# A graph convolution's node table stored in eight pieces under the folds, and the sessions' picks made within layer 0

**Profile.** The page is one execution under the profiler, slowest core; times in us unless marked ns, Lnnn a source line. Parts: engine busy times, 40 slices in busy tenths (PEclk is TensorE's granted clock), DMA queues, the critical chain, the costliest instruction groups (busy, mean ns, idle before and its releaser), DMA issues.

```text
span 11910.1 us, 127526 instructions
## 1 busy us (share of the span) xinstructions
PE 6493.5 (55%) x33706; PEld 5660.0 (48%) x33706; DVE 7822.0 (66%) x18015; ACT 1290.2 (11%) x1188; POOL 7657.7 (64%) x8024
## 2 busy tenths in 40 slices
PE   3012555556555555555455555555555555554667
PEld 3012555555555555555445555555555555552333
DVE  9999999988995555555555555555555555555433
ACT  2433222222220000000000000000000000003223
POOL 0002777777777777777667777777777777774342
PEclk9855777777777777777777777777777777776888
DMA  0000222222222222222322222222222222226887
GB/s 19 0 0 26 54 55 54 53 53 53 54 62 54 54 54 54 54 53 54 90 75 58 59 58 59 58 59 58 58 59 58 59 58 55 54 54 114 182 172 209
DMA packets 801633, 763.19 MB, mean 64 GB/s; under 512 B 520739, under 2 KB 634020, under 8 KB 801190
## 3 DMA queue, kind: packets, MB, share of 16 engines
q0 software_dynamic: 256512, 525.85, 20.0%
q1 hardware_dynamic: 543202, 229.23, 6.8%
q10 hardware_dynamic: 1732, 5.87, 0.1%
HBM read 562.34 MB, written 198.00 MB: 64 GB/s over the span
## 4 chain that ended last, share of the span: by engine, by line
POOL 39%; issue 20%; PE 15%; DMA 14%; DVE 10%; SPq 1%; ACT 1%; POOLq 0%; DVEq 0%; ACTq 0%
POOL room L538 39%; PE banks L639 12%; DMA room<-h_table,edges 5%; DMA room<-in_emb,edges 5%; DMA out_scores<-room 4%; PE banks L718 2%; DVE table L1136 2%; DVE table L1133 2%; DVE table L1167 1%; DVE table L1170 1%; DVE table L1155 1%; SPq L460 1%; DVE room L1406 1%; DVE room L1408 1%; PE banks L581 0%
## 5 line engine op out<-in xcount | busy, mean ns | idle before, releaser
L639 PE MATMUL banks<-room 128*128 128x128 f32 x30464 | 5526.0, 356 | 4164.2 <-DMA room<-h_table,edges 2089.6
L639 PEld LDWEIGHTS banks<-room 128*128 128x128 f32 x30464 | 5093.2, 261 | 4596.5 <-DMA room<-in_emb,edges 1995.4
L1259 DVE TENSOR_TENSOR table<-table,banks 128x256 f32 x7616 | 3138.4, 412 | 3377.7 <-PE banks L639 3350.9
L538 POOL DMA_INDIRECT room<-in_emb,edges x3808 | 3637.4, 955 | 2264.1 <-DMA tile_place<-tile_places 1103.9
L538 POOL DMA_INDIRECT room<-h_table,edges x3808 | 3620.8, 951 | 1234.8 <-issue 1045.8
L1234 DVE TENSOR_SCALAR room<-row_f,edges 128x256 f32<-128x256 f32 x7616 | 3160.4, 415 | 3.4 <-DMA tile_place<-tile_places 3.3
L561 POOL DMA_INDIRECT room<-g_table,room x400 | 398.3, 996 | 603.2 <-PE banks L700 408.6
L718 PE MATMUL banks<-table,room 128*128 (+1 forms) x1184 | 627.3, 683 | 275.8 <-ACT room L933 226.8
L896 ACT ACTIVATE room<-table 128x896 f32 (+1 forms) x42 | 39.8, 949 | 4791.4 <-DVE table L1259 4782.9
L718 PEld LDWEIGHTS banks<-table,room 128*128 128x128 f32 x1184 | 245.3, 217 | 616.4 <-issue 577.7
L602 PE MATMUL banks<-ident,table 128*128 128x128 f32 x208 | 48.3, 421 | 779.3 <-DVE table L1139 772.6
(11 more groups left out here) (182 smaller groups left out, 2770.6 us busy)
## 6 DMA issues: line engine op xcount, KB each, us to landing
out_scores<-room SPq DMA_DIRECT2D x288, 512.0 KB, 2.7
room<-in_emb,edges POOLq DMA_INDIRECT x3808
room<-h_table,edges POOLq DMA_INDIRECT x3808, 2.5
h_table<-table SPq DMA_DIRECT2D x1, 18816.0 KB, 67.9
room<-in_emb SPq DMA_DIRECT2D x98, 192.0 KB, 2.6
g_table<-table SPq DMA_DIRECT2D x1, 18816.0 KB, 67.9
edges<-sorted_edges SPq DMA_DIRECT2D x952, 12.0 KB
tile_place<-tile_places SPq DMA_DIRECT2D x952, 0.0 KB
```

Source lines behind the costliest of these rows:

```text
L538: pool.indirect_dma_start(rows[:, q % 4 * QUARTER + t, :], None, source, bass.IndirectOffsetOnAxis(edges[q // 2][:, at:at + 1], 0),).then_ ...
L639: last = pe.matmul(product_ps(q, t)[:, h * DIM:(h + 1) * DIM], places[:, (q % 2) * QUARTER + t, h * P:(h + 1) * P], rows[:, q % 4 * QUARTE ...
L1259: dve.tensor_tensor(into, into, product_ps(q, t), ALU.add).then_inc(folds[y] if t < QUARTER - 1 else folded[y][q % 4], 1)
```

**Old kernel.**

| | us |
|---|---|
| median of 3 runs | 11939.9 (11938.62 to 11941.83) |
| profiled execution, its own time | 11911.91 |
| span of its profile | 11910.1 |
| GpSimd (POOL) busy | 7657.7 (64%) |
| VectorE (DVE) busy | 7822.0 (66%) |
| TensorE (PE) busy | 6493.5 (55%) |
| ScalarE (ACT) busy | 1290.2 (11%) |
| mean granted TensorE clock | 0.769 |

**Task.**

```python
def _global_item_conv(emb, rows, cols, vals, layers):      # 37501 nodes x 128, 450000 edges, layers = 2
    h = emb; acc = emb
    for _ in range(layers):
        h = segment_sum(vals[:, None] * h[cols], rows, num_segments=n)
        acc = acc + h
    return acc / (layers + 1)

g = _global_item_conv(item_emb, adj_indices[0], adj_indices[1], adj_values, 2)
hidden = g[items]                                          # 1024 sessions x 50 items
seq_hidden = take_along_axis(hidden, alias_inputs[:, :, None], axis=1)
sess = seq_hidden.sum(axis=1)
q, k, v = sess @ Wq.T + bq, seq_hidden @ Wk.T + bk, seq_hidden @ Wv.T + bv
w = softmax(einsum('bd,bld->bl', q, k) / sqrt(128))
select = 12.0 * normalize(einsum('bl,bld->bd', w, v))
scores = select @ normalize(g).T                           # 1024 x 37501
```

**Patch.** ScalarE instead of SyncE stores the table, in both layers, by eight DMAs of 34 to 38 blocks, in the order in which set two ends with the bins. For each piece but the last, VectorE counts on the chip how many tiles of set two have a key below the piece's end (seven compares and seven sums over 1 x 1792 elements at the end of the sort of set two), and turns it into a count of half bodies ("turns") that ScalarE reads into registers and waits for. In layer 1 the stores also wait for the last addition of embeddings. Who waited for one store waits for eight. The sessions' items and aliases are loaded before the edges of set two, and one pick is made at the end of each of the first 50 bodies of set two in layer 0.

```diff
@@ -1,3 +1,4 @@
+import struct
 from contextlib import ExitStack
 
 import concourse.bass as bass
@@ -43,6 +44,7 @@
 LOW_BINS = 74
 BIN_SHIFT = 24
 LAST_KEY = float(2 ** 23)
+PIECES = ((129, BINS), (111, 129), (92, 111), (LOW_BINS + 1, 92), (0, 18), (18, 37), (37, 56), (56, LOW_BINS + 1))
 
 
 QUARTER = 4
@@ -226,6 +228,7 @@
 
         src_plane = [plane(keys[1][1], 0), plane(vals[1][1 - last_vals], 1)]
         val_plane = [plane(vals[1][1], 0, F32), plane(keys[1][last_keys], 1, F32)]
+        before_end = plane(vals[1][1 - last_vals], 1, F32)[0:1]
         near_int = [plane(keys[z][1 - last_keys], z) for z in range(SETS)]
         near_plane = [plane(work[:, 2048:4096], 0, F32), near_int[1].bitcast(F32)]
         place_plane = [plane(work[:, 0:2048], 0)[0:1], plane(room[:, 12288:], 1)[0:1]]
@@ -319,6 +322,8 @@
         att, prob = side[:, small + 128:small + 178], side[:, small + 178:small + 228]
         qk = side[:, small + 228:small + 229 + DIM]
         tiny = sb("tiny", [P, 8], F32)
+        tiles_done = sb("tiles_done", [1, len(PIECES) - 1], F32)
+        turns_done = sb("turns_done", [1, len(PIECES) - 1], I32)
 
         banks = ctx.enter_context(nc.psum_tensor("banks", [P, 8, 512], F32))
         counts_ps = [banks[0:HIGHS * COUNT_COLS, 2 * z, 0:LOWS * COUNT_COLS] for z in range(SETS)]
@@ -369,6 +374,9 @@
         vals_taken = [sem(f"vals_taken{z}") for z in range(SETS)]
         heads_saved = [sem(f"heads_saved{z}") for z in range(SETS)]
         records_saved = [sem(f"records_saved{z}") for z in range(SETS)]
+        ends_marked = sem("ends_marked")
+        ends_counted = sem("ends_counted")
+        turns_counted = sem("turns_counted")
         rest_zeroed = sem("rest_zeroed")
         table_zeroed = sem("table_zeroed")
         edges_in = [[sem(f"edges_in{y}{h}") for h in range(4)] for y in range(LAYERS)]
@@ -416,6 +424,16 @@
         taken = [sem(f"taken{k}") for k in range(SCORE_SLOTS)]
         stored = [sem(f"stored{k}") for k in range(SCORE_SLOTS)]
 
+        def piece_of(y, k):
+
+            return slice(PIECES[k][0] * 2, PIECES[k][1] * 2)
+
+        def end_of(k):
+
+            low, high = PIECES[k]
+            bits = (low + 128 - LOW_BINS + 1) * 2 ** BIN_SHIFT - 1 if low >= LOW_BINS else (high + 1) * 2 ** BIN_SHIFT
+            return struct.unpack("<f", struct.pack("<I", bits))[0]
+
         HEADS, RESTS = 16 * (PLANES + 1), 16 * PLANES
         ZERO_WORDS = 1024
         ZERO_CHUNKS = -(-(TABLE_WORDS - 5 * C) // ZERO_WORDS)
@@ -469,16 +487,14 @@
                 load_edges(0, i)
             sp.wait_ge(heads_saved[1], HEADS)
             sp.wait_ge(records_saved[1], RESTS)
-            with sp.Fori(SET_BODIES[0], BODIES) as i:
-                load_edges(0, i)
-
             sp.dma_start(items_i.rearrange("p (g l) -> p g l", l=LENGTH),
                          items.rearrange("(g p) l -> p g l", p=P)).then_inc(items_loaded, 16)
             sp.dma_start(alias_i.rearrange("p (g l) -> p g l", l=LENGTH),
                          alias.rearrange("(g p) l -> p g l", p=P)).then_inc(items_loaded, 16)
+            with sp.Fori(SET_BODIES[0], BODIES) as i:
+                load_edges(0, i)
 
             sp.wait_ge(folded[0][3], TURNS)
-            sp.dma_start(h1_v, table_b).then_inc(h1_written, 16)
 
             @each_turn(sp, EMB_TURNS)
             def _(i):
@@ -489,10 +505,6 @@
 
             with sp.Fori(EMB_TURNS, BODIES) as i:
                 load_edges(1, i)
-
-
-            sp.wait_ge(folded[1][3], TURNS)
-            sp.dma_start(g_v, table_b).then_inc(g_written, 16)
 
 
             @each_turn(sp, SESSION_GROUPS)
@@ -527,7 +539,7 @@
                     for q in range(BODY_GROUPS):
 
                         if y:
-                            pool.wait_ge(h1_written, 16)
+                            pool.wait_ge(h1_written, 16 * len(PIECES))
                         else:
                             pool.wait_ge(heads_saved[0], HEADS)
                         pool.wait_ge(edges_in[y][q // 2], edges_so_far)
@@ -552,7 +564,7 @@
                     groups = held(pool, g + 1)
                     mixed = [held(pool, g * PARTS - PARTS + (x + 1 if x else 0)) for x in range(PARTS)]
                     for x in range(PARTS):
-                        pool.wait_ge(g_written, 16)
+                        pool.wait_ge(g_written, 16 * len(PIECES))
                         pool.wait_ge(indices_ready, groups)
 
 
@@ -877,6 +889,19 @@
             save_records(1)
 
 
+            act.wait_ge(turns_counted, 3)
+            turns_of = [act.value_load(turns_done[0:1, k:k + 1], min_val=SET_BODIES[0] * 2, max_val=TURNS)
+                        for k in range(len(PIECES) - 1)] + [TURNS]
+
+            def store_pieces(y, stored_in, stored):
+                for k, turns in enumerate(turns_of):
+                    act.wait_ge(folded[y][3], turns)
+                    blocks = piece_of(y, k)
+                    act.dma_start(stored_in[:, blocks, :], table_b[:, blocks, :]).then_inc(stored, 16)
+
+            store_pieces(0, h1_v, h1_written)
+
+
             def group_indices(g, k):
                 act.copy(group_items[k], picked_i[:, bass.ds(g * LENGTH, LENGTH)]).then_inc(indices_ready, 1)
 
@@ -885,6 +910,8 @@
             group_indices(1, 1)
 
 
+            act.wait_ge(emb_added, EMB_TURNS)
+            store_pieces(1, g_v, g_written)
             act.wait_ge(folded[1][3], TURNS)
 
             @each_turn(act, NORM_CHUNKS // 2)
@@ -899,7 +926,7 @@
             act.activation(row_scale, row_scale, ACT.Sqrt).then_inc(rooted, 1)
 
 
-            act.wait_ge(g_written, 16)
+            act.wait_ge(g_written, 16 * len(PIECES))
 
             @each_turn(act, NORM_CHUNKS // 2)
             def _(i):
@@ -1185,6 +1212,25 @@
                                          in1=place_step[z], op0=ALU.add, op1=ALU.add).then_inc(places_made[z], 1)
                 yield
 
+            def count_ends():
+                first_keys = sorted_of(keys[1][last_keys], 1)[0:1]
+                for k in range(len(PIECES) - 1):
+                    if k:
+                        dve.wait_ge(ends_counted, k)
+                    dve.tensor_scalar(by_block(before_end), first_keys, end_of(k), None, ALU.is_lt).then_inc(ends_marked, 1)
+                    yield
+                    dve.wait_ge(ends_marked, k + 1)
+                    dve.tensor_reduce(tiles_done[:, k:k + 1], before_end, AX.X, ALU.add).then_inc(ends_counted, 1)
+                    yield
+                dve.wait_ge(ends_counted, len(PIECES) - 1)
+                dve.tensor_scalar(turns_done[:, :], tiles_done[:, :], 15.0, None, ALU.add).then_inc(turns_counted, 1)
+                dve.wait_ge(turns_counted, 1)
+                dve.tensor_scalar(turns_done[:, :], turns_done[:, :], 4, None, ALU.logical_shift_right).then_inc(turns_counted, 1)
+                dve.wait_ge(turns_counted, 2)
+                dve.tensor_scalar(turns_done[:, :], turns_done[:, :], float(SET_BODIES[0] * 2), None, ALU.add
+                                  ).then_inc(turns_counted, 1)
+                yield
+
             def split_keys(z):
                 sorted_keys = sorted_of(keys[z][last_keys].bitcast(I32), z)
                 dve.tensor_scalar(by_block(src_plane[z]), sorted_keys, 65535, None, ALU.bitwise_and
@@ -1206,6 +1252,7 @@
                 if z:
                     yield from split_places(z)
                     dve.wait_ge(places_made[z], 1)
+                    yield from count_ends()
                 yield from split_keys(z)
                 if z == 0:
                     yield from split_places(z)
@@ -1291,36 +1338,40 @@
                     assert next(sorting, True)
                 for q in range(BODY_GROUPS):
                     fold(0, i, q, True, sort_between)
-            with dve.Fori(SET_BODIES[0], BODIES - 1) as i:
-                fold_all(0, i)
-            for q in range(BODY_GROUPS):
-                fold(0, BODIES - 1, q, q < BODY_GROUPS - 2, nothing)
-
-
             dve.wait_ge(items_loaded, 32)
             for x, n, y in ((items_i, N_NODES, items_f), (alias_i, LENGTH, alias_f)):
                 done(dve.tensor_scalar(y, x, 0.0, float(n), ALU.is_lt, ALU.mult))
                 done(dve.tensor_tensor(y, y, x, ALU.add))
             done(dve.tensor_scalar(items_f, items_f, 0.0, float(N_NODES - 1), ALU.max, ALU.min))
-            done(dve.memset(picked, 0.0))
+            dve.memset(picked, 0.0).then_inc(pick_step, 1)
             items_g = items_f.rearrange("p (g l) -> p g l", l=LENGTH)
             alias_g = alias_f.rearrange("p (g l) -> p g l", l=LENGTH)
             match_g = match.rearrange("p (g l) -> p g l", l=LENGTH)
-            @each_turn(dve, LENGTH)
-            def _(j):
-                wait_past(dve, pick_step, j * 2)
+
+            def pick(j):
+                dve.wait_ge(pick_step, j * 2 + 1)
                 dve.scalar_tensor_tensor(
                     out=match_g, in0=alias_g, scalar=row_f[:, bass.ds(j, 1)],
```

(16 more changed lines are left out.)

**Forecast.** Both layers were taken to run at GpSimd's gather pace, one per 1.25 us, with whole-table stores ending last at the layer ends. Gain 87 us less costs of 9, 7 and 4 us: net 67 us, 11873 us, range 11850 to 11903.

**After the run.** New time over old: 0.9941, so faster.

| | before | after |
|---|---|---|
| median (us) | 11940.84 (4 runs) | 11872.57 (4 runs, 11862.97 to 11874.17) |
| profiled execution | 11911.91 | 11862.97 |
| ratio of the times | | 0.9941, interval 0.9924 to 0.9959 |

The changed kernel takes 68.3 us less (0.6%).

A forecast was written before the change was run, and what follows sets the result against it.

The forecast's parts named there:

- First layer end: Between layer 0's last fold and layer 1's first gathers: the restart, released by the store, comes 58 us earlier.
- Second layer end: End of layer 1: without the normalization's 11.3 us pause and with gathers 57 us earlier, the session sum ends 29 us sooner.
- Counting on the chip: Sort of set two: 14 small VectorE operations stretch gathers in seven to ten stretches of 1 us, some 9 us.
- Picks: Layer 0: 50 picks beside gathers, each gather taking 1.08 instead of 0.94 us, cost at most 7 us.
- Early pieces: Stores beside gathers: held rows hide 8.8 us each, but layer 1's burst of about five may not be hidden; 4 us.
- The strongest way to a slower kernel: Rows in hand don't hide the stores: twelve early pieces each delay GpSimd 8.8 us, 106 us together, giving 11975 us.
- A rival: Layer ends, posed with the whole-store experiment: issuing engine gives the gain, so restart stays near 10 us, time near 11873 us.

**Why the prediction was right, and which terms were off.**

The forecast was 11873 us, and 11872.6 us were measured. The main cause is that two stores of the whole table, 18816 KB and 67.9 us each, no longer stand between a layer's last fold and what follows it. With both stores whole again and all else kept, the kernel took 11943.2 us where the kernel before took 11924.7 on the same chip: without the pieces, the rest of the change only costs.

- **First layer end, forecast -58 us: right.** The share of the last piece, 38 of 294 blocks, gave 8.8 us, with 2 us more as an estimate; that piece landed 10.1 us after its issue. The gathers of layer 1 restart 10.4 us behind the last fold, 68.8 before: -58.4 us. The forecast read the store as what released the first gather; the trace before names a load of tile places there, which SyncE could issue only when it was free of its own store. That the store was the limit is shown by the run in which ScalarE stored the whole table and SyncE's loads were out within 8 us: the gathers restarted 68.5 us behind the last fold, released by the store. That the picks (50 steps in which VectorE selects the sessions' items) had to leave this gap too is shown by the run in which only they went back behind the last fold: the store lands as early, but GpSimd gets only sixteen gathers ahead and then waits 44.5 us for VectorE; that kernel is 32.8 us faster than the one before, instead of 68.3.
- **Second layer end, forecast -29 us: right.** Before, normalization paused 11.3 us for the store, and the reduction that waited for the session's last gathers came 27 us behind normalization's end. After, five reductions follow the normalization without a wait for a gather, and the first session sum ends 119.4 instead of 147.5 us behind the last fold: -28.1 us. With g alone stored whole again this took 145.5 us, and the kernel was 41.4 us faster than the kernel before instead of 68.3.
- **Counting on the chip, forecast 9 us: nearly right.** Gathers 1900 to 2000, beside which VectorE counts, took 138.6 us with the counting and 131.4 us with the counts as constants, as in the kernel before. It is not VectorE's time that costs but GpSimd's: seven compares stretch the gathers that they meet, from 0.94 to between 1.9 and 2.3 us, while a gather that runs wholly beside one of the seven sums, 2.00 us long, takes 0.94 to 1.02 us. Of the seven stretched gathers six end 0.12 us after their compare and one 0.83 us after it. (The forecast took its price from a gather of 2.63 us, which ran beside a shift over 128 x 1792 elements.)
- **Picks, forecast at most 7 us: too small.** In the kernel that has the picks within layer 0 and no early pieces, the time from gather 2064 to the last gather of layer 0 was 11.8 us longer than in the kernel before. (The changed kernel lost 13.0 us there, early pieces included, and two more kernels with both 14.0 and 16.3; with the picks back behind the fold it was 1.6 us.) The failed step was to take the price from a gather that ran beside back-to-back picks (1.08 instead of 0.94 us) and to charge each pick with that 0.14 us. In layer 0 a pick stretches a gather by 0.28 to 0.45 us in 32 of 50 bodies (a body is 32 gathers and has one pick). One gather that is not stretched and one that is, in the trace of the changed kernel:

```profile
3713.85 1.00 POOL L550 DMA_INDIRECT room<-in_emb,edges  x1 [0.30 <-issue]
3713.96 0.62 DVE L1353 SCALAR_TENSOR_TENSOR room<-room,row_f 128x400 f32<-128x400 f32 x1
...
3833.26 0.62 DVE L1353 SCALAR_TENSOR_TENSOR room<-room,row_f 128x400 f32<-128x400 f32 x1
3833.45 1.26 POOL L550 DMA_INDIRECT room<-in_emb,edges  x1 [0.31 <-issue]
```

  The price hangs on where the gather starts. The 32 stretched gathers are those that start 0.05 to 0.22 us after the first operation of a pick, and end 1.44 us after it, or 0.79 to 0.81 us after it, early in the pick's second operation, and end 2.05 us after it. The 46 others that touch a pick take 0.94 to 1.01 us. Beside the back-to-back picks every gather started 0.95 to 0.98 us after a pick and ended 2.06 us after it, so it took only 1.08 to 1.11 us: the forecast had seen one position of the two engines, and a cheap one.
- **Early pieces (all but the last of each store), forecast 4 us, for the burst of five in layer 1: too large.** From the start of the burst 64 gathers took 80.55 us; the same 64 took 80.57 us in the kernel before and 80.54 us in the one that stores the table whole. In layer 0, the execution with seven early pieces and no picks lost the 1.6 us above. (The forecast counted twelve early pieces; with seven in each layer there are fourteen.) The strongest way to a slower kernel that the forecast named, each early piece delaying GpSimd by its own 8.8 us to 11975 us in all, did not happen. A store beside the gathers makes them land later: in the trace with the picks behind the fold, which records landings, gathers in the burst landed after 5.4 to 6.4 us instead of 2.4 to 2.5, and four of the five pieces after 19 to 22 us instead of 10.5. But the gathered rows of four groups of four tiles are held, and GpSimd paces the layer by issuing, one gather each 1.25 us, and not by landing.

The misses had opposite signs: forecast 9 + 7 + 4 = 20 us; measured, from the start to the last fold of layer 0, 7.2 (counting) + 0.7 (where the sessions' items are made ready) + 13.0 (picks and early pieces) and 0.9 us of small shifts ahead of the counting and behind the last gather: 21.8 us. Layer 1 took 2.0 us less than before, which is less than two executions of it differ by. That the total fits to within 0.5 us is luck: terms cancel, and the four times of the changed kernel alone spread over 11 us.

The Trainium skill, in SBUF — State Buffer, section "SBUF: two separate sides", says that VectorE and GpSimd share one pair of SBUF ports under an exclusive lock, which VectorE takes in a 2-port mode or, against a GpSimd operation that reads SBUF, with two SBUF inputs, and that a DMA issued from GpSimd's queue waits to write its descriptors while VectorE runs a 2-port operation. The trace agrees in kind, though it shows neither ports nor modes: gathers of 1.9 to 2.3 us beside one-input compares of 1.67 us, of 1.22 to 1.39 us beside picks with two SBUF inputs, and of 0.94 to 1.02 us beside sums of 2.00 us. The same skill, in DMA: Bandwidth & Descriptors, section "Queues, rings and completion order", says that each DMA engine takes turns between the queues that have work for it; the pieces and the gathers that both advanced in the burst, each landing later than alone, agree with that.

A rival was that the gain came from the other issuing engine, as SyncE's next edge load had been held for 64.5 us behind its own store. With the whole store issued by ScalarE the edge loads went out within some 8 us and the gathers still restarted 68.5 us behind the last fold, against 68.8 before. The held queue was real and cost next to nothing there; whether it would cost something had SyncE issued the pieces was not tried.

**What to carry to other kernels.**

Where a large result must be in DRAM before the next stage may gather from it, store what is final while the rest is still being made: only the last piece then stands in the way (8.8 us of 67.9). Look for what else hides in the gap that such a store leaves, here 71 us of picks, and move it in the same step, or about half of the gain stays away. Price what is moved beside an engine that paces the kernel by how it stretches that engine's instructions, and not by its own time; and look at more than one position of the two against each other, as the same pick cost a gather nothing or 0.45 us.

**What the runs showed of the hardware.**

- Stores of 2176 to 2432 KB landed in 9.6 to 10.6 us beside running gathers. Of five issued one right behind the other, the first landed in 10.5 us and the rest in 19 to 21 us each; their issues held ScalarE's queue for 33.9 us. DMA moved 201 GB/s over that stretch of 80 us, gathers included, and GpSimd's pace stayed.
- An operation on one partition (1 x 1792) held GpSimd as one on 128 partitions did: a gather beside it took 1.9 to 2.3 us, beside a shift over 128 x 1792 elements 1.97 and 2.25 us in the same trace and 2.63 and 2.59 us in the trace before. On one partition and on 128, the stretched gather ended 0.12 or 0.83 us after the operation.
- A store of 18816 KB held the next DMA of the same engine's queue for 64.5 us, but not that of another engine's: SyncE's loads took 0.5 to 1.2 us each beside ScalarE's whole store.
- Over six executions of nearly equal programs on two chips, attention and scores took 990 to 1014 us and layer 1 from its 33rd gather on 4746 to 4758 us. Differences of the size of the terms above can be read in a trace stage by stage, but not in one pair of times.
